# GpSimd adds the second graph layer's bias to the residual; the first weight square moves ahead of the adjacency's turn

**Trace summary.** One profiled execution on the slowest core, in us unless ns is written; L12 is line 12 of the kernel. 1 busy time (PEld: TensorE's weight loads), 2 busy tenths in 40 slices (PEclk: granted clock), 3 DMA queues, 4 the chain that ended last, 5 costly groups with the idle time before them and its releaser, 6 DMA issues.

```text
span 1965.5 us, 36602 instructions
## 1 busy us (share of the span) xinstructions
PE 1905.1 (97%) x14582; PEld 1404.4 (71%) x14582; DVE 1588.9 (81%) x4411; ACT 962.3 (49%) x1894; POOL 159.1 (8%) x206
## 2 busy tenths in 40 slices
...
DMA packets 23738, 44.82 MB, mean 23 GB/s; under 512 B 2704, under 2 KB 2960, under 8 KB 23568
## 3 DMA queue, kind: packets, MB, share of 16 engines
...
## 4 chain that ended last, share of the span: by engine, by line
PE 75%; DVE 19%; ACT 2%; issue 2%; POOL 2%; DMA 0%; DVEq 0%; ACTq 0%; POOLq 0%
PE bank_a L614 13%; PE bank_b L614 12%; PE bank_b L679 8%; PE bank_a L679 8%; PE bank_a L636 6%; PE bank_b L636 6%; PE bank_b L496 4%; DVE stats_a L1001 3%; PE bank_a L496 2%; PE bank_b L764 2%; PE bank_a L556 1%; PE bank_b L796 1%; PE bank_a L557 1%; PE bank_a L652 1%; PE bank_b L652 1%
## 5 line engine op out<-in xcount | busy, mean ns | idle before, releaser
L679 PE MATMUL bank_b<-w_vo_h,hT_b 128*128 128x512 f16 x512 | 168.0, 379 | 0.0
L679 PE MATMUL bank_a<-w_vo_h,hT_a 128*128 128x512 f16 x512 | 168.0, 379 | 0.0
L614 PE MATMUL bank_a<-hT_a,w_lang_h 128*128 128x256 f16 x704 | 128.0, 273 | 0.0
L614 PE MATMUL bank_b<-hT_b,w_grav_h 128*128 128x256 f16 x704 | 127.1, 274 | 0.9 <-ACT hT_b L868 0.9
L614 PE MATMUL bank_b<-hT_b,w_lang_h 128*128 128x256 f16 x704 | 126.1, 273 | 0.0
L614 PE MATMUL bank_a<-hT_a,w_grav_h 128*128 128x256 f16 x704 | 125.9, 272 | 0.0
L614 PE MATMUL bank_b<-hT_b,w_grav_l 128*128 128x256 f16 x448 | 104.7, 274 | 1.1 <-DVE hT_b L1085 1.0
L614 PE MATMUL bank_a<-hT_a,w_grav_l 128*128 128x256 f16 x448 | 103.5, 273 | 0.0
L614 PE MATMUL bank_a<-hT_a,w_lang_l 128*128 128x256 f16 x448 | 103.0, 273 | 0.0
L614 PE MATMUL bank_b<-hT_b,w_lang_l 128*128 128x256 f16 x448 | 103.0, 273 | 0.0
L679 PE MATMUL bank_b<-w_vo_l,hT_b 128*128 128x512 f16 x256 | 97.0, 379 | 0.0
...
## 6 DMA issues: line engine op xcount, KB each, us to landing
...
```

The costliest lines, as they stand in the source:

```text
L614: mm = pe.matmul(to, block, hT[s][part][:, dt, :], start=part == 0 and e == 0 and n == 0, stop=part == 1 and n == DT - 1, skip_group_check ...
L679: mm = pe.matmul(bank[s][1 + half][:], hT[s][a][:, dt, half * P:(half + 1) * P], w[b][:, dt, :], start=dt == 0 and a == b, stop=dt == DT - ...
```

**Timings so far.**

| what | value |
|---|---|
| median of 3 runs (lowest to highest) | 1966.29 us (1965.86 to 1967.26) |
| the profiled execution's own time | 1967.2 us |
| its span in the trace | 1965.5 us |
| mean granted TensorE clock | 0.995 |
| TensorE matmul busy | 1905.1 us, 97% |
| TensorE weight load busy | 1404.4 us, 71% |
| VectorE busy | 1588.9 us, 81% |
| ScalarE busy | 962.3 us, 49% |
| GpSimd busy | 159.1 us, 8% |
| chain that ended last | TensorE 75%, VectorE 19%, ScalarE 2%, GpSimd 2%, issue 2% |

**Task.**

```python
h = jnp.maximum(_layernorm(x, axis=-1), 0.0)
x = x + _L0_gnn_ref(h, L0_gnn_wq, L0_gnn_wk, adj, L0_gnn_bm)      # attention over the features
h = jnp.maximum(_layernorm(x, axis=-1), 0.0)
x = x + _L1_gnn_ref(h, adj, ...)                                  # two kernels, mixed
h = jnp.maximum(_layernorm(x, axis=-1), 0.0)
x = x + _L2_gnn_ref(h, adj, adj, L2_gnn_bias)
h = jnp.maximum(_layernorm(x, axis=-1), 0.0)
x = x + _L3_gnn_ref(h, adj, ...)                                  # as layer 1, other weights

def _L2_gnn_ref(x, support, kernel, bias):
    W = support * kernel                      # adj * adj
    out = jnp.einsum('bnf,nm->bmf', x, W)
    return out + bias                         # bias: one value per feature
```

**Change tried.** The two bias matmuls of each support step and the split of the bias go away. GpSimd adds the bias row, in float32, to the residual `xs` in place, after normalisation of layer 2 has read it; VectorE's `add_2` waits for that addition too. In the head, `W0SQ0` (the first tile of the first weight's square) stands ahead of `W0MR` and `W0AD` (the adjacency's turn), and the warm-up has 34 transposes instead of 18. The order lists of all engines are written anew, with many steps moved by one or a few places; GpSimd's has the new steps `BB`.

```diff
             def support(s, j, layer, n):
-                if not later(j):
-                    pe.wait_ge(bias_split, 1)
                 pe.wait_ge(x2_done[s], x2_done.at(j, 2))
-                for mt in range(CT):
-                    pe.matmul(bank[s][mt][:], pick3[:], bias3[:], start=True, stop=False)
                 pe.wait_ge(hh_done[s], hh_done.at(j, 2))
...
                 for mt in range(CT):
-                    multiply(bank[s][mt][:], left(mt), right, hi)
+                    multiply(bank[s][mt][:], left(mt), right, hi, start=True)
...
             def warm_up(s, j, layer, n):
                 pe.wait_ge(consts_made, 4)
-                for k in range(18):
+                for k in range(34):
                     pe.transpose(bank[1][2][:, 0:P], ident[:], ident[:])
...
             def add_2(s, j, layer, mt):
+                dve.wait_ge(biased[s], biased.at(j, mt + 1))
                 dve.wait_ge(y_ps[s], y_ps.at(j, 2 + mt + 1))
...
-            def bias_parts(s, j, layer, n):
-                dve.wait_ge(v_landed, VECTORS)
-                dve.wait_ge(consts_made, 9)
-                link(dve.tensor_scalar(bias_row[:], bias_row[:], l2_scale[:], None, ALU.mult))
-                link(dve.tensor_scalar(bias3[:], bias_row[:], 1.0, None, ALU.mult))
...
+            def add_bias(s, j, layer, nt):
+                if not later(j):
+                    pool.wait_ge(v_landed, VECTORS)
+                pool.wait_ge(t_done[s], t_done.at(j, 2 + nt + 1))
+                pool.tensor_tensor(xs[s][:, nt, :], xs[s][:, nt, :], bias_row[:], ALU.add).then_inc(biased[s], 1)
```

The start of TensorE's head list and GpSimd's loop list:

```diff
-            W0WU W0AD W0MR W0SQ0 W0SQ1 W0SQ2 W0SQ3 W1SQ0 W1MR W1SQ1 W0LT0 W1SQ2 a0QA W0LT1 a0AH0 W1SQ3 W2TU
+            W0WU W0SQ0 W0MR W0SQ1 W0AD W0SQ2 W0SQ3 W1SQ0 W1MR W1SQ1 W0LT0 a0QA a0AH0 W0LT1 W1SQ2 W1SQ3 W2TU
...
-            A0ST a2ST b1ST a3ST B0ST a3DL b1DL b2ST A1ST b3ST b3DL A1DL""",
+            a1DL A0ST a2ST a2BB0 b1ST a2BB1 a3ST B0ST a3DL b1DL b2ST b2BB0 A1ST b2BB1 b3ST b3DL""",
```

More of the change, by code:

```diff
@@ L43 @@
         "head": """
-            W0WU W0AD W0MR W0SQ0 W0SQ1 W0SQ2 W0SQ3 W1SQ0 W1MR W1SQ1 W0LT0 W1SQ2 a0QA W0LT1 a0AH0 W1SQ3 W2TU
[L45 to L52, removed]
-        "loop": """
[L54 to L58, removed]
@@ L59 @@
-        "tail": """
[L60 to L67, removed]
+            W0WU W0SQ0 W0MR W0SQ1 W0AD W0SQ2 W0SQ3 W1SQ0 W1MR W1SQ1 W0LT0 a0QA a0AH0 W0LT1 W1SQ2 W1SQ3 W2TU
@@ new lines @@
+            a0AH1 W2MR W3PR0 W1LT0 a0QK W3PR1 W3PR2 W3PR3 W1LT1 W4SQ0 W3MR W4SQ1 W4SQ2 a0AT0 W4SQ3 W5SQ0 W4MR
+            a0AT1 a0AT2 W4LT0 a0AT3 W4LT1 W5SQ1 W5SQ2 W5SQ3 W6TU a0OT W5MR W7PR0 W7PR1 a1T W5LT0 W7PR2 W7PR3
+            a1G0 W5LT1 a1G1 W6MR a1L0 a1L1 a1GG a1GL a1TG a1V0 a1TL b0QA a1RL b0AH0 b0AH1 a1V1 a1KT a1V2 a1V3
+            b0QK a1Y0 a1Y1 b0AT0 a2S b0AT1 b0AT2 b0AT3 b0OT a3T A0QA A0AH0 A0AH1 b1T A0QK b1G0 b1G1 a3G0 a3G1
+            a3L0 a3L1 a3GG a3GL b1L0 a3TG a3V0 a3TL a3RL a3V1 b1L1 b1GG b1GL a3KT b1TG b1V0 b1TL b1RL a3V2 a3V3
@@ new lines @@
+            b1V1 a3Y0 a3Y1 b1KT b1V2 b1V3 A0AT0 b1Y0 b1Y1 B0QA A0AT1 A0AT2 A0AT3 A0OT b2S B0AH0 B0AH1 A1T B0QK
+            A1G0 A1G1 A1L0 b3T A1L1 b3G0 b3G1 b3L0 b3L1 b3GG b3GL b3TG A1GG A1GL b3V0 b3TL b3RL A1TG A1V0 A1TL
+            A1RL A1V1 b3V1 b3KT b3V2 b3V3 A1KT A1V2 A1V3 b3Y0 b3Y1 A1Y0 A1Y1 B0AT0 B0AT1 B0AT2""",
+        "loop": """
+            b0AT3 A0QA b0OT A0AH0 A0AH1 a2S b1T A0QK b1G0 b1G1 b1L0 b1L1 a3T b1GG a3G0 a3G1 a3L0 a3L1 a3GG a3GL
+            b1GL a3TG a3V0 a3TL a3RL b1TG b1V0 b1TL b1RL b1V1 a3V1 a3KT a3V2 a3V3 b1KT b1V2 b1V3 a3Y0 a3Y1 b1Y0
+            b1Y1 A0AT0 A0AT1 A0AT2 A0AT3 B0QA A0OT B0AH0 b2S B0AH1 A1T B0QK A1G0 A1G1 A1L0 A1L1 b3T A1GG b3G0
+            b3G1 b3L0 b3L1 b3GG b3GL b3TG A1GL b3V0 b3TL b3RL A1TG A1V0 A1TL A1RL b3V1 A1V1 b3KT b3V2 b3V3 A1KT
+            A1V2 A1V3 b3Y0 b3Y1 A1Y0 A1Y1 B0AT0 B0AT1 B0AT2""",
@@ new lines @@
+        "tail": """
+            b0AT3 A0QA b0OT A0AH0 A0AH1 a2S b1T A0QK b1G0 b1G1 b1L0 b1L1 a3T b1GG a3G0 a3G1 a3L0 a3L1 a3GG a3GL
+            b1GL a3TG a3V0 a3TL a3RL b1TG b1V0 b1TL b1RL b1V1 a3V1 a3KT a3V2 a3V3 b1KT b1V2 b1V3 a3Y0 a3Y1 b1Y0
+            b1Y1 A0AT0 A0AT1 A0AT2 A0AT3 B0QA A0OT b2S B0AH0 B0AH1 A1T A1G0 A1G1 B0QK A1L0 b3T A1L1 b3G0 b3G1
+            b3L0 A1GG b3L1 b3GG b3GL A1GL b3TG b3V0 b3TL b3RL A1TG A1V0 A1TL A1RL A1V1 b3V1 b3KT b3V2 b3V3 A1KT
+            A1V2 A1V3 b3Y0 b3Y1 A1Y0 A1Y1 B0AT0 B0AT1 B0AT2 B0AT3 B0OT A2S B1T B1G0 B1G1 B1L0 A3T B1L1 A3G0 A3G1
+            A3L0 A3L1 A3GG A3GL B1GG B1GL B1TG B1V0 B1TL B1RL A3TG B1V1 A3V0 A3TL A3RL B1KT B1V2 B1V3 B1Y0 B1Y1
+            A3V1 A3KT A3V2 A3V3 B2S B3T B3G0 B3G1 B3L0 B3L1 B3GG B3GL B3TG B3V0 B3TL B3RL A3Y0 B3V1 A3Y1 B3KT
+            B3V2 B3V3 B3Y0 B3Y1""",
@@ L87 @@
-        "tail": """
[L88 to L95, removed]
+            W0C W0CO W0AD a0H0 a0H1 W0HI W0EX W0LW0 a0QK W1CO W2CO W0LW1 a0AH0 a0AH1 W1HI W1LW0 a0UV a0EV0 a0EV1
@@ new lines @@
+            a0EH0 W3CO a0EV2 a0EH1 a0EV3 W1LW1 W3HI W4CO a0EH2 a0EH3 W4HI W4LW0 a0OM0 a0OM1 W4LW1 W5CO W6CO
+            a0AT0 a0AT1 a1T0 a1T1 W5HI W7CO W5LW0 W5LW1 a1G0 a1G1 W7HI a1L0 b0H0 a1L1 a1CG a1CL b0H1 b0QK a1EG
+            a1KL a1V0 a1KT b0AH0 b0AH1 a1V1 b0UV b0EV0 b0EV1 b0EH0 b0EV2 b0EH1 a2H0 a2H1 b0EV3 b0EH2 A0H0 A0H1
+            b0EH3 b0OM0 b0OM1 b0AT0 b0AT1 A0QK A0AH0 a3T0 A0AH1 b1T0 b1T1 a3T1 A0UV A0EV0 A0EV1 a3G0 a3G1 b1G0
+            b1G1 a3L0 A0EH0 A0EV2 a3L1 a3CG a3CL b1L0 A0EH1 a3EG A0EV3 a3KL b1L1 a3V0 b1CG B0H0 b1CL b1EG A0EH2
@@ new lines @@
+            a3KT a3V1 b1KL b1V0 B0H1 b1KT A0EH3 b1V1 a3ST b2H0 A0OM0 A0OM1 b2H1 B0QK A0AT0 A0AT1 B0AH0 B0AH1
+            A1T0 A1T1 B0UV b3T0 A1G0 b3T1 A1G1 B0EV0 B0EV1 B0EH0 B0EV2 b3G0 A1L0 b3G1 B0EH1 b3L0 B0EV3 B0EH2
+            b3L1 A1L1 b3CG b3CL b3EG A1CG A1CL b3KL A1EG A1KL b3V0 A1V0 B0EH3 b3KT b3V1 A1KT A1V1 b3ST""",
+        "loop": """
+            A0H0 A0H1 b0OM0 A0QK b0OM1 a2H0 b0AT0 b0AT1 a2H1 A0AH0 A0AH1 b1T0 b1T1 b1G0 b1G1 A0UV a3T0 a3T1 b1L0
+            A0EV0 b1L1 a3G0 A0EV1 A0EH0 a3G1 a3L0 a3L1 A0EV2 B0H0 A0EH1 a3CG A0EV3 b1CG A0EH2 a3CL b1CL a3EG
+            b1EG a3KL a3V0 b1KL b1V0 a3KT B0H1 a3V1 A0EH3 b1KT b1V1 a3ST b2H0 b2H1 A0OM0 A0OM1 A0AT0 A0AT1 B0QK
+            B0AH0 B0AH1 A1T0 A1T1 A1G0 B0UV A1G1 B0EV0 B0EV1 B0EH0 b3T0 b3T1 B0EV2 B0EH1 A1L0 B0EV3 A1L1 b3G0
+            b3G1 b3L0 B0EH2 b3L1 b3CG b3CL A1CG A1CL b3EG b3KL A1EG A1KL A1V0 B0EH3 b3V0 A1KT b3KT b3V1 A1V1
+            b3ST""",
@@ new lines @@
+        "tail": """
+            A0H0 A0H1 b0OM0 b0OM1 A0QK a2H0 b0AT0 b0AT1 a2H1 A0AH0 A0AH1 b1T0 b1T1 A0UV b1G0 A0EV0 b1G1 a3T0
+            a3T1 b1L0 b1L1 A0EV1 A0EH0 A0EV2 a3G0 a3G1 A0EH1 a3L0 A0EV3 A0EH2 a3L1 a3CG b1CG a3CL b1CL a3EG b1EG
+            B0H0 a3KL b1KL b1V0 A0EH3 a3V0 a3KT a3V1 b1KT B0H1 b1V1 a3ST b2H0 b2H1 A0OM0 A0OM1 B0QK A0AT0 A0AT1
+            B0AH0 A1T0 A1T1 A1G0 B0AH1 B0UV b3T0 b3T1 A1G1 A1L0 B0EV0 B0EV1 B0EH0 B0EV2 b3G0 B0EH1 A1L1 b3G1
+            b3L0 B0EV3 B0EH2 B0EH3 b3L1 b3CG A1CG b3CL A1CL b3EG b3KL A1EG A1KL b3V0 A1V0 b3KT b3V1 A1KT A1V1
+            b3ST B0OM0 B0OM1 A2H0 B0AT0 B0AT1 A2H1 B1T0 B1T1 B1G0 A3T0 A3T1 A3G0 A3G1 A3L0 B1G1 B1L0 B1L1 A3L1
+            A3CG A3CL B1CG B1CL B1EG B1KL B1V0 B1KT B1V1 A3EG A3KL A3V0 A3KT B2H0 B2H1 B3T0 B3T1 B3G0 A3V1 B3G1
+            B3L0 B3L1 B3CG B3CL B3EG B3KL B3V0 A3ST B3KT B3V1 B3ST""",
@@ L98 @@
         "head": """
[L99 to L108, removed]
@@ L109 @@
-            B0E3 b3L0 b3L1 b3DG B0E4 b3DL A1DG A1DL b3RW b3RL b3BG A1RW b3K A1RL A1BG A1K A1V0 b3V0 b3KT b3V1
-            A1KT A1V1 b3Y0 b3Y1""",
-        "loop": """
[L112 to L119, removed]
@@ L120 @@
-        "tail": """
-            A0BS0 A0BS1 a1Y0 A0ST a1Y1 a2BS0 A0N a2BS1 a2ST A0H0 A0H1 b0RS b0OM0 b0OM1 a2N A0QM a2H0 b0X0 b0X1
-            b1BS0 b1BS1 b1ST a2H1 b1N A0AH0 A0AH1 b1T0 b1T1 A0Q B0BS0 a2S0 B0BS1 b1G0 a2S1 a3BS0 a3BS1 a3ST b1G1
-            a3N a3T0 a3T1 b1L0 b1L1 b1DG a3G0 B0ST A0E0 a3G1 a3L0 A0E1 a3L1 a3DG A0E2 a3DL B0N A0E3 b1DL a3RW
-            a3RL a3BG b1RW a3K b1RL b1BG b1K a3V0 a3KT a3V1 b1V0 b1KT b1V1 B0H0 A0E4 a3Y0 a3Y1 b1Y0 b1Y1 b2BS0
-            b2BS1 b2ST B0H1 b2N A0RS A0OM0 A0OM1 b2H0 b2H1 A0X0 A0X1 A1BS0 A1BS1 A1ST b2S0 B0QM A1N b2S1 A1T0
-            A1T1 b3BS0 b3BS1 b3ST B0AH0 b3N B0AH1 B0Q b3T0 b3T1 B0E0 A1G0 B0E1 B0E2 b3G0 B0E3 B0E4 b3G1 b3L0
-            A1G1 b3L1 b3DG b3DL A1L0 A1L1 A1DG A1DL b3RW b3RL b3BG A1RW b3K A1RL A1BG A1K b3V0 b3KT b3V1 A1V0
+            W0MX a0BS0 W0SC W0SQ a0BS1 a0ST a0N W1MX W0AD W1SC b0BS0 a0H0 a0H1 a0QM W0LO W2MX W2SC a0AH0 a0AH1
@@ new lines @@
+            a0Q a0E0 b0BS1 a0E1 b0ST W1LO W3MX W3SC W3LO a0E2 W1FA W4MX a0E3 W4SC a0E4 a0RS a0OM0 a0OM1 W4LO b0N
+            W5MX a0X0 a0X1 a1BS0 a1BS1 a1ST W5SC a1N A0BS0 a1T0 a1T1 A0BS1 W5LO W6MX a1G0 W6SC a1G1 W7LO a1L0
+            a1L1 a1DG b0H0 a1DL b0H1 a1RW a1RL a1BG a1K b0QM A0ST a1V0 b0AH0 b0AH1 a1KT a1V1 b0Q W3FA a1Y0 a1Y1
+            a2BS0 a2BS1 b0E0 a2ST b0E1 a2N A0N a2H0 a2H1 b0E2 b0E3 a2S0 a2S1 a3BS0 b0E4 a3BS1 A0H0 a3ST b0RS
```

(60 more changed lines are left out.)

8 lines of the change are left out of this document (4 added, 4 removed).

**Estimate beforehand.** TensorE was taken to bound the kernel where the change acts. 1966.3 - 13.8 (matmuls) + 1.6 (lost filler) + 1.5 (additions' hold-ups) - 0.7 (head) = 1954.9 us; predicted 1955 us, range 1947 to 1966.

**After the run.** New time over old: 1.0193, so slower.

| | before | after |
|---|---|---|
| median of the runs | 1966.34 us (5 runs) | 2004.45 us (5 runs, 2001.99 to 2005.33) |
| ratio, with 95% interval | | 1.0193 (1.0182 to 1.0204) |
| span of the profiled execution | 1965.5 us | 2002.5 us |
| mean granted TensorE clock | 0.995 | 0.993 |
| TensorE matmul busy | 1905.1 us | 1905.6 us |

What follows compares the result with a forecast made beforehand.

Steps and rivals of the forecast that it cites:

- The cost of the additions beside VectorE: Support steps: an addition can hold up the next GpSimd power operation and slow VectorE, which has some 16% slack; 1.5 us added.
- The way to the other side: Rival: VectorE stands still while GpSimd adds, 64 x 1.0 us, half shows; 1984 us; slower by over 0.2% given 0.12.
- The length of an addition: Each of 64 GpSimd additions of 128x512 estimated at 1.0 us, 64 us on an engine 8% busy.
- What the matmuls are worth: Before every support step, two matmuls leave TensorE: 64 x 0.215 = 13.8 us saved, 1.6 us given back as filler.
- The result of the addition in time: The addition's result is wanted only when the support matmuls end, about 3 us after normalisation.
- The head and the new order: Head: square ahead of the adjacency fills part of the 4.8 us wait, 0.7 us saved; new order of steps, zero.

**Why the prediction was wrong.**

**The main cause.** The kernel is 38 us slower because GpSimd's 128x512 additions hold VectorE. While one ran, a VectorE normalisation (float32, SBUF to SBUF) took 1.48 us instead of 0.54, and the instruction that makes the low 16-bit part of h (two tensors from SBUF) 1.44 us instead of 0.68, 42.6 us over the run. TensorE is fed by exactly these steps and idled 36.4 us more. With the same additions moved to where VectorE reads PSUM, the kernel took 1965.3 us instead of 2004.5, and with the additions cut to 2 of 512 columns 1961.2 us. Against the 1966.2 us of the kernel before, the change is then still worth nothing that can be measured when its additions are whole. It is not a wait for data: the held normalisation and the addition worked on different samples' tiles.

The Trainium skill states this in "SBUF — State Buffer", section "Who interferes with whom": a VectorE instruction in a two-port mode (tensor_scalar can be in one), or with two SBUF inputs while the GpSimd instruction reads SBUF, contends with GpSimd, and the one that starts first has the shared ports for its whole length while the other blocks; one SBUF input outside those modes does not contend. The trace agrees with that rule in who was held: the tensor_scalar from SBUF by 0.93 us and the instruction with two SBUF tensors by 0.75 us, in one case by 1.1 us. Those of the same shape with one tensor in PSUM ran beside the addition unchanged, and so did a tensor_scalar of 128x256 from PSUM (0.47 us with and without an addition beside it). With the additions put into the old order of steps, a reduction of four columns from SBUF met them and kept its 0.15 us. No run here shows the ports themselves or the mode of the normalisation, only who was held and for how long.

Point by point:

- **The cost of the additions beside VectorE: the step that failed.** The prediction put 1.5 us on the additions holding up a GpSimd power operation and slowing VectorE, as VectorE had some 16% of slack. It was 39.1 us, the difference that moving the additions made, and 43.2 us against additions of two columns. The slack was an average over 1,300 us. The additions met VectorE at places where TensorE waits for it next, the other slot's normalisation and the low part of h (a slot is one of the two samples that are worked on side by side), and the order on GpSimd's list made them meet each time. A pair got 2.5 us longer (115.7 to 118.2) while VectorE was held for 2.7 us in it (42.6 us in 16 pairs). The forecast was 49.5 us too low; 41.7 us of that are this term, and 7.8 us the matmuls' (below).
- **The way to the other side.** The prediction had this very mechanism as its strongest rival: VectorE stands still while GpSimd adds, 64 us, of which half shows, 1984 us. VectorE was held in 48 of 64 additions, for 42.6 us, and almost all of it showed; the additions in whole cost 43.2 us where the rival had 32. Its chance, 0.12 for any slower outcome, was too low for what happened. The rival's time fell 20 us short, nearly half of it because it, too, took 13.8 us for the matmuls.
- **The length of an addition.** 1.0 us was estimated from a GpSimd pass of 0.62 us with one input. Measured are 1.26 us where no normalisation was running at its start and 1.50 us where one was, 1.39 us on average. VectorE's own plain addition of that size takes 0.69 us. The Trainium skill's "GPSIMD Engine Reference", section "Engine selection", has elementwise additions on VectorE, as GpSimd is about 2 times slower with two inputs; the trace agrees, with 1.26 against 0.69 us, 1.8 times.
- **What the matmuls are worth.** 64 x 0.215 = 13.8 us, less 1.6 us that had been filler. The rate was right: in slot b the support step became 0.44 us shorter without its two matmuls (2.70 instead of 3.14 us). But the net was only 4.4 us, between the run with the new order and the matmuls (1965.6 us) and the one with additions of 2 columns (1961.2 us). In slot a the step took 3.50 us instead of 3.51: TensorE idled 0.38 us before its last four matmuls, waiting for the low part of h, and that wait rose from 0.6 us in the run to 5.3. Of slot b's 0.44 us about 0.3 is left in the time per pair (116.0 to 115.7 us); where the rest goes was not looked into. The prediction looked only at the high part of h, and in slot b only; in slot a the matmuls filled a wait that came later. This term was mis-sized too, by 7.8 us after what had been taken off it for filler.
- **The result of the addition in time.** The forecast was that `add_2` would not wait for it. It does not, even with the additions moved later.
- **The head and the new order.** Forecast: 0.7 us and zero. With both and the matmuls kept the kernel took 1965.6 us, 0.6 us under before, within the uncertainty. The loop got 0.5 us longer per pair and the head and tail shorter, which cancels; so neither part was small by itself.

Of 38.1 us, then: 39.1 that moving the additions took away, and 4.1 that the full additions cost in the head and the tail even when moved (1965.3 against 1961.2 us for tiny ones, at the same time per pair; VectorE is still held there five times), less 4.4 us for the matmuls and 0.6 for the order, which is within the uncertainty.
